# Low halves of the first image on GpSimd, its statistics in a row on VectorE, and other slots for the second image's

## The edit

Five things. In the first image, GpSimd makes the whole low half of tiles 0 and 1 (`LOP0`), where it made three quarters, and VectorE does nothing for them but count. VectorE then does the statistics of the four tiles in a row; the products of the batch-norm parameters stand behind the blocks, and tile 2 of `x` is loaded ahead of the weights. `shift_a` is written as a `tensor_scalar` where it was a `scalar_tensor_tensor`, in both images. ScalarE evicts its first two blocks just before the two high halves of tile 3. For the second image, `stat_a`, `spread_a` and `hi_a` stand in other slots (u, j) of the pointwise convolution, and `low_a` of tile 1 stands ahead of `scale_a` of tile 2.

```diff
--- before.py
+++ after.py
@@ -72,7 +72,7 @@
     HR = ROWS // 2
     H = P // 2
     LOP = 3 * N // 8
-    LOP0 = (3 * N // 4, 3 * N // 4, LOP, LOP)
+    LOP0 = (N, N, LOP, LOP)
     PW = WW + 2
     def on_vector(n):
 
@@ -374,11 +374,11 @@
         y_out = [sem(f"y_out{u}", PARTS, 16) for u in range(T)]
 
 
-        FIRST_V, FIRST_A = 2, 1
-
-        SETUP_W = 14 + T
-        SETUP_D = 13 + T
-        SETUP_B0 = 14 + 4 * T
+        FIRST_V = 2
+
+        SETUP_W = 5 + T
+        SETUP_D = 8 + T
+        SETUP_B0 = 8 + 4 * T
 
         def place_T(e):
 
@@ -454,11 +454,11 @@
             sp.dma_start(staged(0, 0)[:, N // 2:N], xv[0, 0, :, N // 2:N]).then_inc(x_in[0], 16)
             sp.wait_ge(x_half, 16)
             sp.dma_start(staged(0, 1), xv[0, 1]).then_inc(x_in[1], 16)
+            sp.dma_start(staged(0, 2), xv[0, 2]).then_inc(x_in[2], 16)
             sp.dma_start(pw_raw.rearrange("p (u c) -> p u c", u=T),
                          pw_w.rearrange("(u p) c h w -> p u (c h w)", p=P)).then_inc(w_in, 16)
             sp.dma_start(taps[:], dw_w.rearrange("(t p) o h w -> p t (o h w)", p=P)).then_inc(taps_in, 16)
-            for t in range(2, T):
-                sp.dma_start(staged(0, t), xv[0, t]).then_inc(x_in[t], 16)
+            sp.dma_start(staged(0, T - 1), xv[0, T - 1]).then_inc(x_in[T - 1], 16)
 
             sp.wait_ge(taps_ok, 3)
             sp.dma_start(taps_hl[0:H, :, :, 1, :], taps_hl[H:P, :, :, 0, :]).then_inc(tsw_in, 16)
@@ -578,7 +578,7 @@
             pow_a(0, 1)
             lo_a(0, 0)
             pow_a(0, 2)
-            pool.wait_ge(setup_v, 11)
+            pool.wait_ge(setup_v, 5)
             pool.tensor_tensor(b0_norm, b0_norm, half_c[0:K], ALU.pow).then_inc(setup_p, 1)
             lo_a(0, 1)
             pow_a(0, 3)
@@ -757,7 +757,7 @@
                         if j == NC - 1:
                             over(b, u, j)
 
-                        for k, at in enumerate(((1, 2), (1, 3), (2, 3), (2, 4), (3, 3), (3, 3), (3, 6), (3, 6))):
+                        for k, at in enumerate(((1, 2), (1, 3), (2, 4), (2, 5), (3, 4), (3, 4), (3, 6), (3, 6))):
                             if not last and (u, j) == at:
                                 hi_a(b + 1, k // 2, k % 2, b)
                 if not last:
@@ -774,16 +774,15 @@
             for t in range(T):
                 act.wait_ge(a_nb, t + 1)
                 act.activation(staged(0, t), staged(0, t), ACT.Identity, bias=nb_a[t], scale=s_a[t]).then_inc(a_norm, 1)
-                hi_a(0, t, 0, None)
-                hi_a(0, t, 1, None)
+                for h in range(2):
+                    if t == T - 1:
+                        take_block(0, early[h])
+                    hi_a(0, t, h, None)
                 if t == 1:
                     for i in range(T):
                         act.wait_ge(setup_t, 2 + i)
                         act.activation(w16[:, i, 0, :], banks[:, i, :], ACT.Identity).then_inc(setup_a, 1)
-                if t == 2:
-                    for e in early[:FIRST_A]:
-                        take_block(0, e)
-            for e in early[FIRST_A:]:
+            for e in early[2:]:
                 take_block(0, e)
             for b in range(B):
                 body(b, b == B - 1)
@@ -823,7 +822,7 @@
 
             def shift_a(batch, t):
                 dve.wait_ge(a_pow, nth(a_pow, batch, t + 1))
-                dve.scalar_tensor_tensor(nb_a[t], gm[:, 0:1], -1.0, s_a[t], ALU.mult, ALU.mult).then_inc(a_nb, 1)
+                dve.tensor_scalar(nb_a[t], gm[:, 0:1], s_a[t], -1.0, ALU.mult, ALU.mult).then_inc(a_nb, 1)
 
 
             def scale_a(batch, t):
@@ -1109,8 +1108,8 @@
                     finish(b, 1)
                     stats_a(nb, 2)
                     spread_a(nb, 2)
+                    low_a(nb, 1)
                     scale_a(nb, 2)
-                    low_a(nb, 1)
                     finish(b, 2)
                     take_block(nb, 0)
                     take_block(nb, 1)
@@ -1166,46 +1165,34 @@
             step(dve.tensor_scalar(prm[:, V1, :], prm[:, V1, :], EPS_BN, None, ALU.add))
             step(dve.tensor_scalar(prm[:, V2, :], prm[:, V2, :], EPS_BN, None, ALU.add))
             shift_a(0, 0)
+            dve.wait_ge(bas_in, 16)
+            step(dve.tensor_tensor(work[:, 2, 0:T * K], work[:, 0, 0:T * K], work[:, 0, 0:T * K], ALU.mult))
+            for t in range(2):
+                dve.sem_inc(a_lov, 1)
             stats_a(0, 1)
             spread_a(0, 1)
             variance_a(0, 1)
-
-
-            dve.wait_ge(setup_p, 2)
-            step(dve.tensor_tensor(prm[:, G1, :], prm[:, G1, :], prm[:, V1, :], ALU.mult))
-            step(dve.tensor_tensor(prm[:, G2, :], prm[:, G2, :], prm[:, V2, :], ALU.mult))
-            step(dve.tensor_tensor(prm[:, DWB:DWB + 1, :], prm[:, DWB:DWB + 1, :], prm[:, M1:M1 + 1, :], ALU.subtract))
-            step(dve.tensor_tensor(prm[:, PWB, :], prm[:, PWB, :], prm[:, M2, :], ALU.subtract))
-            step(dve.tensor_tensor(prm[:, DWB, :], prm[:, DWB, :], prm[:, G1, :], ALU.mult))
-            step(dve.tensor_tensor(prm[:, PWB, :], prm[:, PWB, :], prm[:, G2, :], ALU.mult))
-
-
-            dve.wait_ge(bas_in, 16)
-            step(dve.tensor_tensor(work[:, 2, 0:T * K], work[:, 0, 0:T * K], work[:, 0, 0:T * K], ALU.mult))
             shift_a(0, 1)
-            low_a(0, 0)
             stats_a(0, 2)
             spread_a(0, 2)
             variance_a(0, 2)
             dve.wait_ge(setup_t, 2 + T)
             step(dve.tensor_copy(b0_norm, b0_sq))
             shift_a(0, 2)
-            low_a(0, 1)
             stats_a(0, 3)
+            spread_a(0, 3)
+            variance_a(0, 3)
             w16_low(0)
-            spread_a(0, 3)
             w16_low(1)
-            variance_a(0, 3)
+            shift_a(0, 3)
             w16_low(2)
-
+            w16_low(3)
+            assert n[0] == SETUP_W, n[0]
             dve.wait_ge(setup_p, 3)
             step(dve.tensor_scalar(b0_norm, b0_norm, EPS_NORM, None, ALU.add))
-            shift_a(0, 3)
             step(dve.reciprocal(b0_norm, b0_norm))
             step(dve.tensor_scalar(work[0:K, 1, 0:K], ident[0:K, 0:K], b0_norm, None, ALU.mult))
             assert n[0] == SETUP_D, n[0]
-            w16_low(3)
-            assert n[0] == SETUP_W, n[0]
             blocks = [e for e in range(EARLY + 5) if EV_OWNER[e] == 'v']
             for e in blocks[:FIRST_V]:
                 take_block(0, e)
@@ -1224,6 +1211,13 @@
             for e in blocks[FIRST_V + 2:]:
                 take_block(0, e)
 
+            dve.wait_ge(setup_p, 2)
+            step(dve.tensor_tensor(prm[:, G1, :], prm[:, G1, :], prm[:, V1, :], ALU.mult))
+            step(dve.tensor_tensor(prm[:, G2, :], prm[:, G2, :], prm[:, V2, :], ALU.mult))
+            step(dve.tensor_tensor(prm[:, DWB:DWB + 1, :], prm[:, DWB:DWB + 1, :], prm[:, M1:M1 + 1, :], ALU.subtract))
+            step(dve.tensor_tensor(prm[:, PWB, :], prm[:, PWB, :], prm[:, M2, :], ALU.subtract))
+            step(dve.tensor_tensor(prm[:, DWB, :], prm[:, DWB, :], prm[:, G1, :], ALU.mult))
+            step(dve.tensor_tensor(prm[:, PWB, :], prm[:, PWB, :], prm[:, G2, :], ALU.mult))
             dve.wait_ge(taps_in, 16)
             for t in range(T):
                 ins = dve.tensor_scalar(taps[:, t, :], taps[:, t, :], prm[:, G1, t:t + 1], TAP_SCALE, ALU.mult, ALU.mult)
@@ -1529,10 +1523,10 @@
                         pointwise(b, u, j, [T - 1] if u * NC + j < AHEAD else range(T))
                         if last:
                             continue
-                        for t, at in enumerate(((0, 5), (1, 0), (2, 3), (3, 3))):
+                        for t, at in enumerate(((0, 5), (1, 2), (2, 6), (3, 4))):
                             if (u, j) == at:
                                 stat_a(b + 1, t)
-                        for t, at in enumerate(((0, 6), (1, 3), (2, 4), (3, 4))):
+                        for t, at in enumerate(((0, 6), (1, 4), (2, 7), (3, 5))):
                             if (u, j) == at:
                                 spread_a(b + 1, t)
                         if u == T - 1:
@@ -1560,19 +1554,19 @@
                     ins = mm(banks[:, t, u * P:(u + 1) * P], pw_raw[:, u * C + t * P:u * C + (t + 1) * P], scaled,
                              start=True, stop=True)
                 ins.then_inc(setup_t, 1)
-            pe.wait_ge(setup_v, 10)
+            pe.wait_ge(setup_v, 4)
+            pe.wait_ge(a_var, 2)
             for t in range(T):
                 ins = mm(b0_sq, work[:, 2, t * K:(t + 1) * K], one_c, start=(t == 0), stop=(t == T - 1))
             ins.then_inc(setup_t, 1)
             stat_a(0, 2)
             spread_a(0, 2)
             keep_warm(WARM_LOW, 4)
+            stat_a(0, 3)
+            spread_a(0, 3)
             pe.wait_ge(a_lov, 2)
             pe.wait_ge(a_lop, 2)
-            stat_a(0, 3)
-            turn_block(0, 0)
-            spread_a(0, 3)
-            for e in range(1, 3):
+            for e in range(3):
```

## The computation

```python
    # layer 0, on _gn(x): K = 64 bases, three stages
    f = feats.reshape(B, C, H * W)
    b = _l2norm(bases, axis=1)
    for _ in range(3):
        attention = softmax(einsum('bcn,bck->bnk', f, b), axis=2)
        attention_normed = _l1norm(attention, axis=1)
        b = _l2norm(einsum('bcn,bnk->bck', f, attention_normed), axis=1)
    x = x + einsum('bck,bnk->bcn', b, attention)
    # layer 1, on _gn(x): 3x3 depthwise, then 1x1, each with batch norm, relu and prune
    h = conv(x, dw_w, groups=C) + dw_b
    h = prune(relu(_bn(h, bn1)), 4.0)
    h = conv(h, pw_w) + pw_b
    h = prune(relu(_bn(h, bn2)), 0.001)
    x = x + h

def _gn(v, G=32, eps=1e-5):
    g = v.reshape(B_, G, C_ // G, H_, W_)
    m = jnp.mean(g, axis=(2, 3, 4), keepdims=True)
    s = jnp.var(g, axis=(2, 3, 4), keepdims=True)
    return ((g - m) / jnp.sqrt(s + eps)).reshape(v.shape)
```

## Baseline

| | before |
|---|---|
| time, median of 3 runs | 684.72 us |
| time of the profiled execution | 684.69 us |
| its span, slowest core | 682.9 us |
| spans of the 8 cores | 673.5 to 682.9 us |
| busy: TensorE, VectorE, ScalarE, GpSimd | 87%, 66%, 54%, 28% |

### One profiled run, no edit

How to read it: one execution, slowest core, us unless ns; L and a number is a source line. 1 busy time by engine, 2 the same in 40 slices (tenths; PEclk the granted TensorE clock), 3 DMA queues, 4 the chain that set the end, 5 groups by cost and what they waited for, 6 DMA issues and landing times.

```text
span 682.9 us, 16720 instructions; the slowest of 8 cores (673.5 to 682.9 us)
## 1 busy us (share of the span) xinstructions
PE 591.3 (87%) x7273; PEld 337.4 (49%) x7273; DVE 452.5 (66%) x692; ACT 365.7 (54%) x521; POOL 190.3 (28%) x134
## 2 busy tenths in 40 slices
PE   0344979989999999979797899899999999999993
PEld 0323764848554445434343584748554444444441
DVE  4789674536389999874677586445469999811333
ACT  0457452212339897847455843222327988775563
POOL 1542212331114674303020302332212765410000
PEclk9976999999999999999898999999989999999997
DMA  8900010001265552612714050000345553003333
GB/s 245 316 2 1 2 65 2 4 1 27 101 165 159 159 152 70 239 49 76 246 68 180 1 187 2 3 1 12 115 116 151 157 160 92 22 9 116 124 123 123
DMA packets 28410, 65.56 MB, mean 96 GB/s; under 512 B 5898, under 2 KB 14130, under 8 KB 26930
## 3 DMA queue, kind: packets, MB, share of 16 engines
q1 hardware_dynamic: 27760, 64.35, 29.9%
q10 hardware_dynamic: 578, 0.15, 0.1%
HBM read 35.82 MB, written 17.83 MB: 79 GB/s over the span
## 4 chain that ended last, share of the span: by engine, by line
PE 68%; DVE 18%; DMA 6%; ACT 4%; issue 2%; POOL 2%; DVEq 0%; ACTq 0%; SPq 0%
PE banks L1420 18%; PE banks L1447 17%; PE banks L1280 9%; PE banks L1313 7%; DVE bn_s L803 4%; PE banks L1320 3%; DMA pad<-x 3%; DMA stage<-x 2%; PE banks L1426 2%; DVE feat L1047 2%; PE banks L1381 2%; PE banks L1296 2%; PE banks L1382 2%; DVE feat L840 2%; DVE small L826 1%
## 5 line engine op out<-in xcount | busy, mean ns | idle before, releaser
L1447 PE MATMUL banks<-pix,w 128*128 128x512 f16 x768 | 174.3, 388 | 0.2
L1422 PE MATMUL banks<-att,diag 64*64 64x512 f16 x648 | 148.1, 382 | 0.0
L1420 PE MATMUL banks<-pad,diag 64*64 64x512 f16 x648 | 148.1, 382 | 0.0
L1424 PE MATMUL banks<-att,diag 64*64 64x512 f16 x648 | 148.0, 382 | 0.0
L1426 PE MATMUL banks<-pad,diag 64*64 64x512 f16 x648 | 148.0, 382 | 0.0
L1447 PEld LDWEIGHTS banks<-pix,w 128*128 128x128 f16 x768 | 76.2, 100 | 93.0 <-issue 9.3
L1420 PEld LDWEIGHTS banks<-pad,diag 64*64 64x64 f16 x648 | 67.6, 107 | 64.1 <-issue 13.1
L1019 DVE SCALAR_TENSOR_TENSOR banks<-feat,small,banks 128x1024 f32<-128x1024 f32 (+1 forms) x72 | 91.3, 1270 | 2.2 <-PE banks L1426 0.7
L541 POOL TENSOR_TENSOR pix<-work,pix 128x1024 f16<-128x1024 f32 x32 | 68.3, 2134 | 84.1 <-ACT pix L650 84.1
L660 ACT ACTIVATE att<-banks,c,i 128x512 f32<-128x512 f32 x64 | 49.5, 776 | 62.6 <-PE banks L1447 51.1
L1426 PEld LDWEIGHTS banks<-pad,diag 64*64 64x64 f16 x648 | 67.6, 107 | 6.7
(11 more groups left out here) (217 smaller groups left out, 1133.1 us busy)
## 6 DMA issues: line engine op xcount, KB each, us to landing
stage<-x SPq DMA_DIRECT2D x32, 512.0 KB, 4.5
y<-feat SPq DMA_DIRECT2D x64, 256.0 KB, 3.1
att<-pad SPq DMA_DIRECT2D x128, 82.5 KB, 2.3
pad<-x SPq DMA_DIRECT2D x3, 2048.0 KB, 10.4
stage<-x SPq DMA_DIRECT2D x2, 2048.0 KB, 10.2
stage<-x SPq DMA_DIRECT2D x2, 1024.0 KB, 8.6
att<-x SPq DMA_DIRECT2D x1, 2048.0 KB, 20.3
feat<-x SPq DMA_DIRECT2D x1, 2048.0 KB, 21.6
```

The lines of the kernel that those rows point to most:

```text
L1420: mm(out[1][0:H], diag[0:H, t % 2, ws, i, 0, :], img16[0:H, xs, r + HR:r + ROWS, dx:dx + WW], start=first, stop=end)
L1422: mm(out[1][H:P], diag[0:H, t % 2, ws, i, 1, :], swap[0:H, k_sw, xs, dy:dy + HR, dx:dx + WW], start=first, stop=end)
L1424: mm(out[0][0:H], diag[H:P, t % 2, ws, i, 1, :], swap[H:P, k_sw, xs, dy:dy + HR, dx:dx + WW], start=first, stop=end)
L1447: ins = mm(pw_ps[n], w16[:, t, ws, u * P:(u + 1) * P], hid[:, j, t, hs, :], start=(t == 0 and ws + hs == 0), stop=(t == T - 1 and ws == 1))
```

## Timing with the edit

The kernel now needs 1.6% less time.

The changed kernel took 673.4 us (673.43, 673.44 and 673.76), against 684.7 us before: the ratio is 0.9837 with a 95% interval of 0.9808 to 0.9866, so it is faster by 1.6%.

The account below looks back on a forecast made before the run. Before the first softmax and between the images, a per-tile chain, not matmuls, was taken to bound TensorE. 684.7 - 9 (first image) - 6 (between images) = 669.7 us; predicted 670 us, 661 to 681 in 8 of 10 cases.

Parts of the forecast that it names:

- The first term: First image, before the first softmax: VectorE's holds under GpSimd subtractions go away; 9 us gained at the softmax.
- the second term: Between the images: later slots fill most of TensorE's 5.02 and 4.71 us waits for statistics; 6 us gained, tensor_scalar shift included.
- the holds: First image, VectorE under GpSimd subtraction: 5.92 us on a parameter product, 6.39 on tile 2's shift, about 3 on tile 3's.
- the 1.2 us each that the prediction gave to the two low halves: First image: low halves of tiles 0 and 1 leave VectorE, 1.2 us each.
- Tile 3's normalising: First image: its start, at 63.24 us before, should come at 50 to 53 us.
- The spread: First image, tiles 2 and 3: its small products can be held, counted at 1.5 to 3 us.
- the 1 to 3 us that the prediction gave to this: First image: the weights now land behind tile 2 and hold TensorE 1 to 3 us more.
- one link: Between the images: tile 2's load still waits for the first output tile's store, so only some of the gain is kept.

## Afterwards

### Why the prediction was half right

The prediction was 670 us by two terms: 9 us gained in the first image, and 6 us between the two images. The kernel went from 684.7 to 673.4 us. The first term had the right mechanism, holds of VectorE that go away, and was too small; the second was wrong.

**The main cause.** VectorE no longer stands still under GpSimd's subtractions in the first image. Before, a VectorE instruction with two inputs in SBUF that met one ended only with it: a product of 4 elements took 5.92 us, a shift of one element 6.39 us, and the statistics of the next tile waited behind them. After, the two subtractions of tiles 0 and 1 are longer, 7.98 us and 7.96 us, but what VectorE has beside them is a shift as `tensor_scalar`, 0.21 us, and `bn_stats`, 4.83 us for eight, neither of which is held. The first softmax came 11.3 us earlier in the mean over the cores, and the time fell by 11.3 us. With the second image's slots put back as before, and only the first image and the form of the shift changed, the kernel took 673.5 and 675.9 us, beside 686.0 for the kernel before.

**Neither of two parts gains without the other.** The prediction listed the holds as if each went with its instruction. In the changed kernel little that can be held was left beside the first two subtractions, 2.20 us on the spread, so this did little harm to the sum; but a part alone has another worth, as a hold passes to the next such instruction in VectorE's queue. With only the shift rewritten, the low half behind it took 7.34 us and the kernel 686.8 us, beside 686.0 for the kernel before. With the changed kernel, but VectorE making a quarter of the low halves of tiles 0 and 1 again, those two instructions took 6.90 and 7.34 us, and the kernel 685.6 and 686.2 us. With the changed kernel, but the shift in its old form, the shifts took 7.89 and 8.33 us and the kernel 689.2 us. So the 1.2 us each that the prediction gave to the two low halves was the wrong price: each took the hold as soon as nothing in front of it did. That the parameter products alone would bring a hold back was not run. Nor was the old order of the loads run by itself: before, the load of tile 2 landed at 30.25 us, and after, its statistics started at 29.21 us, so loading it ahead of the weights is worth about 1 us by estimate.

The Trainium skill, "GPSIMD Engine Reference", section "Key points", says that GpSimd shares its SBUF interfaces with VectorE and contends with VectorE instructions that have two SBUF inputs or run in a 2-port mode. The traces agree for two inputs: 7.89 us for a one-element `scalar_tensor_tensor` under a 7.95 us subtraction, while the low half of the weights, a `tensor_tensor` with one input in PSUM and one in SBUF, took 0.69 us beside a subtraction and as long without one. An instruction with one tensor input can be held too: the second image's scaling, a `tensor_scalar` of 4,096 columns, took 4.92 us beside a GpSimd subtraction and 2.41 us without. No trace shows in which mode it ran.

**Details of the first image.** Tile 3's normalising was forecast for 50 to 53 us and came at 50.00. The spread was to be held for 1.5 to 3 us in tiles 2 and 3; it was held in tile 3 alone, 2.20 us. In tile 2, TensorE came late instead: it worked on the weights from 29.63 us and made the averages at 36.53 us, for which VectorE waited 2.39 us in place of the 0.68 of tile 1, an extra that lies within the 1 to 3 us that the prediction gave to this; the spread's products ran at 37.14 us, behind the end of the first subtraction at 36.99. Of the 13.2 us at tile 3's normalising, 10.7 were left at the softmax in that core; 1.2 of the loss are the parameter products, which now stand there. The forecast of 9 us was 2.3 us too low.

**The step that failed.** The prediction read TensorE's idle times of 5.02 and 4.71 us at the statistics of the second image's tiles 2 and 3 as time to be won by placing that work later, and kept 6 us of it. Nothing came: from the second image's first statistics to its first softmax took 116.0 us before and 115.8 us after. With the slots alone changed, the kernel took 686.4 us beside 686.0 (ratio 1.0002, 0.9985 to 1.0019). The idle time only moved: in the slowest core waits for statistics fell from 13.4 to 2.8 us, waits for VectorE's evictions of transposed blocks rose from 0.5 to 9.3 us. Up to tile 3's statistics, TensorE is hardly what this stretch waits for: with the first statistics at 285.0 us before and 274.7 after, and tile 3's at 363.7 and 350.8, the chain of work that ended last holds no instruction of TensorE from 294.1 to 338.6 us and from 344.4 to 369.1 before, and none from 283.8 to 349.2 us after. It goes by loads and stores, ScalarE, VectorE and GpSimd. The prediction had named one link, that the load of tile 2 waits for the store of the first output tile. It does so by way of the halves of tile 0: after the change, ScalarE's first high half started at 301.62 us, released by that store, GpSimd's low half ended at 312.53, and the load was issued at 312.60. From the second image's first statistics to the issue of that load took 38.0 us before and 37.9 us after, so TensorE's lead was worth nothing up to there.

In this same chain a hold goes the other way, in both kernels: VectorE's low half of tile 0 (2.83 us) starts 0.04 us ahead of GpSimd's, which then takes 5.75 us after the change and 5.74 before, in place of 3.10. The load waits for both. No run took this hold away.

Further on, the load of tile 3 was issued 2.7 us earlier within the stretch in the slowest core, and that was lost again behind tile 3's statistics. VectorE's low half of tile 2 waited 4.45 us for ScalarE's high half, which had been given a later slot, and held up tile 3's variance behind it, though TensorE's part of the spread was done at 361.2 us. And the rewritten shift saved nothing there: it fell from 3.05 to 0.21 us, but the scaling behind it took 4.92 us in place of 2.41. With the scaling moved ahead of that low half, the stretch behind tile 3's statistics became 1.1 us shorter in the mean, and the kernel took 673.6 us. Where that 1 us went is open: the part behind the second image's first softmax took 279.9 us in place of 278.5, but the kernel with a quarter of the low halves on VectorE, run on the same chip as this one, took 280.1 us for that part as well. TensorE is on the chain again behind tile 3's statistics, for 25.6 of 42.1 us after the change and 16.7 of 39.4 before, which may be a limit of its own; this was not tested.

**The chances.** The prediction gave 0.53 to a gain over 2% and 0.43 to less. The measured 1.6% falls in the second, because the second term was nothing.

### What to carry to other kernels

A short VectorE instruction that ends only with the GpSimd instruction beside it is held, and in these runs the price of the hold belonged to the place in the queue and not to the instruction: it went only when every instruction there that can be held was gone, rewritten, or moved. Long GpSimd work is best laid beside VectorE work that a trace shows to run through, here `bn_stats` and a `tensor_scalar` of one column.

Idle time of a busy engine is a gain only if that engine sets the end of its stretch. Follow what it waits for back to the last load or store, and measure the stretch between two such marks: if that length is set elsewhere, work placed into the idle time gives another wait.

### What the runs showed of the hardware that had not been expected

The hold passes on, also to a short one-input form: with the new shift alone, a `tensor_scalar` of 64 columns took 2.62 us beside a 3.10 us subtraction, where it took 0.25 us before, while `tensor_scalar` of one column took 0.21 us in the same place. Contention goes both ways: a GpSimd subtraction of 1,536 columns, 3.10 us where it started first, took 5.75 us where VectorE's low half (2.83 us) started 0.04 us before it. And not all of GpSimd's work holds: before the change, two products of 4 elements took 0.18 and 0.17 us while GpSimd's power of one column ran for 0.56 us.
